# Softmax probabilities scaled by the reciprocal of their sums on GpSimd instead of VectorE

**Profiler page.** The page is one execution under the profiler, slowest core; times in us unless marked ns, Lnnn a source line. Parts: engine busy times, 40 slices in busy tenths (PEclk is TensorE's granted clock), DMA queues, the critical chain, the costliest instruction groups (busy, mean ns, idle before and its releaser), DMA issues.

```text
span 1008.4 us, 18205 instructions
## 1 busy us (share of the span) xinstructions
PE 792.5 (79%) x5716; PEld 672.6 (67%) x5717; DVE 699.0 (69%) x1724; ACT 519.5 (52%) x1566; POOL 320.7 (32%) x253
## 2 busy tenths in 40 slices
PE   0002699999999999999999998799488487888890
PEld 0002578888888888888888887567366387787770
DVE  0004888989989898998989888589965353556622
ACT  0001477777767777777677776465255132333330
POOL 1000223323233333323233333211406773046165
PEclk9999799999999999999999999899687887989996
DMA  0016950000000000000000000000001233334232
GB/s 33 29 46 189 276 159 0 0 0 0 0 0 0 0 0 0 0 0 0 0 0 0 0 0 2 1 0 1 0 1 43 73 112 89 86 105 123 82 105 71
DMA packets 59484, 40.97 MB, mean 41 GB/s; under 512 B 6854, under 2 KB 54726, under 8 KB 59460
## 3 DMA queue, kind: packets, MB, share of 16 engines
q1 hardware_dynamic: 53924, 31.17, 10.8%
q0 software_dynamic: 4096, 8.40, 2.9%
q10 hardware_dynamic: 1440, 1.11, 0.3%
HBM read 22.57 MB, written 18.09 MB: 40 GB/s over the span
## 4 chain that ended last, share of the span: by engine, by line
PE 34%; DVE 29%; ACT 12%; issue 9%; another core or an unknown queue 8%; POOL 6%; DMA 1%; DVEq 1%; ACTq 0%; POOLq 0%
ACT heads_sb L520 9%; DVE rope_s L764 7%; DVE rope_c L763 7%; PE banks L1142 6%; PE banks L1340 4%; POOL x_rows L459 3%; PE banks L1074 3%; PE banks L1076 3%; PE banks L1075 3%; POOL heads_sb L476 3%; PE banks L1083 3%; PE banks L1324 2%; DVE negmax L780 2%; DVE banks L777 2%
## 5 line engine op out<-in xcount | busy, mean ns | idle before, releaser
L418 POOL TENSOR_TENSOR qk<-rope_c,rope_s 128x1024 f32<-128x1024 f32 x64 | 152.2, 2377 | 360.1 <-DVE rope_s L764 360.1
L520 ACT ACTIVATE heads_sb<-banks,negmax 128x128 f32<-128x128 f32 x512 | 180.1, 378 | 38.7 <-DVE negmax L780 38.7
L1142 PEld LDWEIGHTS banks<-heads_sb 128*128 128x128 f32 x1024 | 124.6, 196 | 12.5 <-issue 6.6
L1142 PE MATMUL banks<-heads_sb 128*128 128x128 f32 x1024 | 129.7, 281 | 2.2 <-ACT heads_sb L513 2.2
L513 ACT ACTIVATE heads_sb<-banks 128x1024 f32<-128x1024 f32 x64 | 65.8, 1028 | 100.9 <-PE banks L1117 100.9
L520 ACT ACTIVATION_READ_ACCUMULATOR heads_sb<-banks,negmax 128x1 f32 x512 | 110.8, 216 | 0.0
L727 DVE TENSOR_TENSOR heads_sb<-heads_sb,rsums 128x512 f32<-128x512 f32 x128 | 91.5, 715 | 4.4
L620 ACT ACTIVATE corr_sb<-banks 128x256 f32<-128x256 f32 x90 | 34.6, 384 | 115.5 <-PE banks L1340 96.6
L1056 PE MATMUL banks<-cst,xn 128*128 128x128 f32 x32 | 10.5, 328 | 105.0 <-DVE xn L699 92.9
L476 POOL DMA_INDIRECT heads_sb<-y_rows,dest x64 | 60.9, 952 | 97.4 <-DMA y_rows<-corr_sb 72.6
L780 DVE TENSOR_REDUCE negmax<-banks 128x4 f32<-128x512 f32 x128 | 88.5, 692 | 4.3
(11 more groups left out here) (199 smaller groups left out, 1796.7 us busy)
## 6 DMA issues: line engine op xcount, KB each, us to landing
x_rows<-zeros SPq DMA_DIRECT2D x2, 2880.0 KB, 16.8
corr_sb<-x_rows SPq DMA_DIRECT2D x30, 192.0 KB, 2.9
y_rows<-corr_sb SPq DMA_DIRECT2D x30, 192.0 KB, 2.1
xs<-in_x SPq DMA_DIRECT2D x4, 512.0 KB, 7.0
w_sb<-in_w SPq DMA_DIRECT2D x1, 2048.0 KB, 10.2
out_x<-xs SPq DMA_DIRECT2D x8, 256.0 KB, 2.6
x_rows<-heads_sb,dest POOLq DMA_INDIRECT x64, 2.2
heads_sb<-y_rows,dest POOLq DMA_INDIRECT x64, 2.5
```

The costliest lines, as they stand in the source:

```text
L418: nc.gpsimd.tensor_tensor(qk[:], rope_c[:], rope_s[:], ALU.add).then_inc(rope_done, 1)
L520: nc.scalar.activation(probs[:, h, :], bank(S_BANK, 2)[:, h * T:(h + 1) * T], ACT.Exp, bias=negmax[:, h:h + 1], accum_out=sums[:, h:h + 1])\
L1142: last = nc.tensor.matmul(bank(O_BANK)[:, 0:E], probsT[:, n, :], v[:, s.parity, n * E:(n + 1) * E], start=(n == 0), stop=(n == HPU - 1))
```

**Timings so far.**

| | before |
|---|---|
| time, median of 3 runs (lowest to highest) | 1011.43 us (1003.85 to 1013.41) |
| profiled execution, span | 1008.4 us |
| busy over the span: PE, DVE, ACT, POOL | 792.5, 699.0, 519.5, 320.7 us |
| busy in the 560 us from 100 to 660: PE, DVE, ACT, POOL | 523.56, 487.77, 393.06, 176.16 us |
| granted TensorE clock in those 560 us, share of full speed | 0.98 |

**Task.**

```python
scores = jnp.einsum('bhqd,bhkd->bhqk', q, k)
scores = jnp.where(causal[None, None], -jnp.inf, scores)
attn = jax.nn.softmax(scores / math.sqrt(DK), axis=-1)
out = jnp.einsum('bhqk,bhkd->bhqd', attn, v)
...
x = x + _L0_attn_ref(_layernorm(x, axis=-1), ...)
```

**Patch.** GpSimd gets a `normalise_probs` of its own, which waits for VectorE's reciprocal (rsum_ready) and multiplies four heads of probabilities in place. It stands first in the slot for the second half of unit s-2, and last, behind the addition of the rotary parts, for the first half of unit s-1. VectorE keeps the two small reciprocals at their old places; since another engine now reads rsums, each waits until the multiplication of the same half of the unit before has been done. TensorE still waits on probs_ready before each four transposes.

```diff
@@ GpSimd @@
+            def normalise_probs(s, lag, a):
+
+                heads = slice(a * HB, (a + 1) * HB)
+                pool.wait_ge(rsum_ready, s.count(-lag) * 2 + a + 1)
+                nc.gpsimd.tensor_tensor(probs[:, heads, :], probs[:, heads, :],
+                                        rsums[:, heads].unsqueeze(2).broadcast_to([P, HB, T]), ALU.mult)\
+                    .then_inc(probs_ready, 1)
+
             def step(s):
+                if s.has(2):
+                    normalise_probs(s, 2, 1)
                 if s.has(0):
...
                     nc.gpsimd.tensor_tensor(qk[:], rope_c[:], rope_s[:], ALU.add).then_inc(rope_done, 1)
+                if s.has(1):
+                    normalise_probs(s, 1, 0)
@@ VectorE @@
                 dve.wait_ge(exp_done, s.count(-lag) * HPU + (a + 1) * HB)
                 heads = slice(a * HB, (a + 1) * HB)
+                if s.at_least(-lag):
+                    dve.wait_ge(probs_ready, s.count(-lag) * 2 + a - 1)
                 nc.vector.reciprocal(rsums[:, heads], sums[:, heads]).then_inc(rsum_ready, 1)
-                dve.wait_ge(rsum_ready, s.count(-lag) * 2 + a + 1)
-                nc.vector.tensor_tensor(probs[:, heads, :], probs[:, heads, :],
-                                        rsums[:, heads].unsqueeze(2).broadcast_to([P, HB, T]), ALU.mult)\
-                    .then_inc(probs_ready, 1)
```

**Forecast.** The prediction took TensorE and one loop through VectorE to bound the self-attention slots. Some 31 pairs of slots at 0.10 us save 3 us, the ends give back about 1 us: about 2 us less, 1009 us, range 994 to 1028.

**Outcome.** New time over old: 1.0055, so slower.

The changed kernel took 1015.72 us (median of 13 runs, 1012.20 to 1019.02) against 1011.28 us of the kernel before (13 runs, 1003.85 to 1013.41). The ratio is 1.0055 with a 95% interval of 1.0034 to 1.0076: slower by half a per cent, clear of the noise. Here and in the table of experiments the ratio is estimated from all runs, so it is not exactly the quotient of the two medians (1.0044 here).

A forecast was written before the change was run, and what follows sets the result against it.

The forecast's parts named there:

- what limits these slots: Self-attention slots: bound by TensorE with one loop through VectorE (projection, rope_c, rope_s); TensorE busy 523.56 of 560 us.
- a loss of 1 us at the ends: A few slots at beginning and end, where nothing hides the slower multiplication on GpSimd, give back about 1 us.
- GpSimd's products arrive in time: Middle slots: two GpSimd multiplications of 1.3 us end near 406.1; the transposes needing them begin at 406.35.
- The danger named as the strongest: GpSimd's broadcast multiplication takes 1.9 us: transposes 0.4 us late in each of 64 slots, 26 us, 1036 us; no own chance.
- can start 0.10 us earlier: One slot of two: rope_c, behind multiplication and normalisation, starts 0.10 us earlier; some 31 pairs of slots, 3 us.
- the bound of that 0.10 us: rope_c starts no sooner than 0.52 us after TensorE's last projection matmul, as in the other slot; it had 0.62 us.

**Why the prediction was wrong.**

The main cause of the measured outcome: a small instruction of VectorE that the diff does not touch, the normalisation that writes xn (the input of the next sequence), can't go on while GpSimd multiplies, and it stands right ahead of rope_c on the path (rope_c is the first rotary multiplication; it reads what TensorE has projected, and TensorE's next work waits for the two rotary multiplications). It took 1.15 instead of 0.34 us, ending 0.09 us after GpSimd, and rope_c came 0.22 us later against TensorE's last matmul (0.84 us after its start instead of 0.62). A pair of slots went from 16.12 to 16.33 us, and the 57 slots in the middle from 459.0 to 465.3 us. With xn alone moved to a time when GpSimd was idle, the changed kernel's 57 slots took 453.9 us and the whole kernel 0.9948 of the time before. The kernel before gains nearly as much from the same move (454.4 us), so without this meeting the offload is worth about 0.5 us there. With only the second half of the heads on GpSimd, just when xn is due, the whole loss was there (465.3 us); with only the first half, done before xn is due, none of it was (459.0 us).

Point by point:

- The forecast was 1009 us, 2 us less than before, with a slower kernel given 0.23 for over 1%. Measured were 1015.72 us and a ratio of 1.0055. The sign was wrong, though the time lay in the range of 994 to 1028 us and within 1%.
- Right: what limits these slots. The loop of projection, rope_c and rope_s with TensorE sets the pace, and VectorE's freed time turned into waiting: its idle time ahead of rope_c rose from 11.3 to 40.8 us between 100 and 600 us.
- Right in kind: the forecast had put a loss of 1 us at the ends, where nothing hides the slower multiplication. The last slot took 0.7 us more, and TensorE waited 1.64 and 0.34 us there for GpSimd's products, where it had waited 1.25 and 0.16 us for VectorE's. Not foreseen: one slot before, a multiplication that had taken 3.58 us on VectorE, beside a scaling of weights on GpSimd, was gone, worth about 1.2 us. Another 1.5 us by which the profiled execution of before was longer at that place were its clock: 16 output matmuls took 3.58 us at a granted clock of 0.55 and 2.05 us at 1.00.
- Right: outside the last slot GpSimd's products arrive in time. In the slot shown, GpSimd was done at 406.55, 0.81 us before the first transpose that reads them. Its multiplication was faster than estimated, 1.04 us and not 1.2 to 1.3. The danger named as the strongest, a multiplication of 1.9 us that makes the transposes late, did not come about. Its own sum was a little off: from 403.41 two such multiplications end at 407.2, not 407.3. It would have given 1036 us, which lay outside the stated range.
- Wrong, the step that failed: that in the slot with the normalisation rope_c "can start 0.10 us earlier". The sum took VectorE's instructions between the multiplication and rope_c at their old durations. The times were on the table: GpSimd was to work from 403.4 to 406.1, and xn, which ran from 405.06 to 405.40 in the kernel before, lies in the middle. Measured were 1.15 us for xn in place of 0.34, and rope_c 0.22 us later, not 0.10 us earlier. That two engines at work at once might lengthen each other's instructions was not weighed at all. The trace of before held a sign of it: VectorE's multiplication had a mean of 715 ns over the span and 692 ns between 100 and 600 us, because one of the 128 took 3.58 us beside GpSimd's scaling of weights.
- Mis-sized, without effect on the sign: the bound of that 0.10 us. It was read from the slot without xn (0.52 us from the start of the last matmul to rope_c). With xn moved away, the slot that had held it reached 0.43 us with the multiplications on GpSimd and 0.46 us with them on VectorE. So 0.16 of the 0.19 us that a pair could shrink were to be had without GpSimd.

The Trainium skill describes this, in "SBUF — State Buffer", section "Who interferes with whom": VectorE's second SBUF port pair is GpSimd's only one, tensor_scalar can enter a two-port mode and then contends with GpSimd, and one of the two then "fully blocks". This case's traces agree on the block: xn ends within 0.1 us of GpSimd's end with one multiplication (1.14 us) and with two (1.15 us). By the same sentence whoever issues first gets through; the recorded starts do not bear that out, since xn, recorded at 405.64, waited for a multiplication of GpSimd recorded at 405.66. The same section says that a VectorE instruction with both inputs in SBUF contends with a GpSimd instruction that reads SBUF; the multiplication on VectorE beside one on GpSimd took 1.21 instead of 0.69 us, which agrees. With at most one input in SBUF and outside that mode it is not to contend: the reciprocal, inside GpSimd's multiplications, took 0.18 us, as it had before. That a port is what the two meet at is the skill's statement; the runs here show who waits for whom, and for how long.

**What to carry to other kernels.**

Before work goes to another engine, lay its new time span over everything that runs on the other engine in that span, unchanged instructions too, and ask of those on the path whether the two can run at once. The wait of this case showed in no releaser; it showed as a longer duration, so compare the mean durations of untouched lines first when a change disappoints. The cure may be order and not place: here one small instruction, moved by less than a slot, took 11.4 us off the 57 middle slots of the changed kernel (465.3 to 453.9), and nearly as much was to be had with the change left out (454.4).

**What the runs showed of the hardware.**

- An instruction of VectorE that was recorded as started just before GpSimd's next one still came behind it: xn at 405.49 and GpSimd's second multiplication near 405.53 (404.51 and half of 2.04), or xn at 405.64 and GpSimd at 405.66. In both it ended with GpSimd's work. The recorded starts alone do not tell who gets through first.
- The waiting goes both ways: GpSimd's bias addition of 0.46 us took 0.91 us when VectorE was in a multiplication on SBUF.
- On GpSimd 512 columns with one operand repeated by broadcast took 1.04 us, less than half of the 2.38 us that 1024 columns with two full operands took.
